# A gated cross-attention and expert block on eight cores: the residual copied into PSUM, the key bias added to the keys, other banks for the second maxima

**Profiler page.** How to read it: one execution, slowest core, us unless ns; L and a number is a source line. 1 busy time by engine, 2 the same in 40 slices (tenths; PEclk the granted TensorE clock), 3 DMA queues, 4 the chain that set the end, 5 groups by cost and what they waited for, 6 DMA issues and landing times.

```text
span 34.3 us, 833 instructions; the slowest of 8 cores (33.3 to 34.3 us)
## 1 busy us (share of the span) xinstructions
PE 28.5 (83%) x302; PEld 19.1 (56%) x302; DVE 21.6 (63%) x80; ACT 16.5 (48%) x42; POOL 10.6 (31%) x26
## 2 busy tenths in 40 slices
PE   1999999999999895947999999999980999989000
PEld 1333098885374512325956398979750999668000
DVE  0890298661299859992733917269899799886400
ACT  0096001649088955969800089740569449800000
POOL 3500026499600049400055000730008950281000
PEclk9999999999999999999999999999999999999998
DMA  0028960079800000000000000000000000000220
GB/s 0 0 51 270 369 166 5 0 176 402 337 4 0 0 0 0 0 19 0 0 0 0 0 0 0 19 0 10 0 0 0 0 0 0 0 0 0 77 74 2
DMA packets 1299, 1.70 MB, mean 50 GB/s; under 512 B 144, under 2 KB 1040, under 8 KB 1296
## 3 DMA queue, kind: packets, MB, share of 16 engines
q1 hardware_dynamic: 1008, 1.32, 12.4%
q10 hardware_dynamic: 288, 0.34, 2.7%
HBM read 1.52 MB, written 0.13 MB: 48 GB/s over the span
## 4 chain that ended last, share of the span: by engine, by line
PE 72%; DVE 10%; ACT 7%; issue 3%; DVEq 0%
PE ps L515 10%; PE ps L471 7%; PE ps L439 7%; PE ps L449 6%; PE ps L434 6%; PE ps L476 5%; PE ps L492 4%; PE ps L421 4%; PE ps L508 3%; DVE act_w L711 3%; PE ps L482 3%; PE ps L487 2%; PE ps L444 2%; PE ps L427 2%; ACT probsT L338 2%
## 5 line engine op out<-in xcount | busy, mean ns | idle before, releaser
L639 DVE TENSOR_REDUCE neg_max<-ps 128x4 f32<-128x512 f32 x8 | 5.1, 684 | 1.8 <-PE ps L439 1.8
L338 ACT ACTIVATE probsT<-ps 128x512 f32<-128x512 f32 x8 | 4.1, 604 | 3.0 <-PE ps L456 3.0
L515 PE MATMUL ps<-const-bfloat16-1.0 128*128 128x512 bf16 x8 | 3.6, 625 | 0.8 <-PEq L860 0.8
L471 PE MATMUL ps<-probsT,keys 128*32 128x128 f32 x64 | 3.3, 279 | 0.7 <-ACT probsT L338 0.7
L434 PE MATMUL ps<-ident,mask_add 128*128 128x512 bf16 x8 | 3.2, 425 | 0.1
L356 ACT ACTIVATE relu<-ps 128x512 f32<-128x512 f32 (+1 forms) x4 | 1.9, 489 | 2.8 <-PE ps L492 2.8
L476 PE MATMUL ps<-probsT,ones_pad 128*32 128x128 f32 x64 | 3.2, 273 | 0.0
L492 PE MATMUL ps<-x1cT,up_sb 128*128 128x128 f32 x24 | 3.2, 275 | 0.0
L276 POOL TENSOR_TENSOR q_only<-qT,first_sb 128x512 f32<-128x512 f32 x2 | 2.1, 1039 | 3.3 <-DVE max L650 3.3
L258 POOL TENSOR_TENSOR rstd<-var_eps,power 128x1 f32<-128x1 f32 x2 | 1.1, 570 | 6.3 <-DVE var_eps L666 6.3
L326 ACT ACTIVATE ps<-mask_add 128x512 f32<-128x512 bf16 x5 | 2.9, 597 | 0.3 <-DVE neg_max L639 0.3
(11 more groups left out here) (108 smaller groups left out, 57.6 us busy)
## 6 DMA issues: line engine op xcount, KB each, us to landing
up_sb<-up_w SPq DMA_DIRECT2D x1, 384.0 KB, 3.6
down_sb<-down_w SPq DMA_DIRECT2D x1, 384.0 KB, 4.2
x_mask_sb<-x_mask SPq DMA_DIRECT2D x2, 128.0 KB, 3.6
first_sb<-first_w ACTq DMA_DIRECT2D x1, 200.0 KB, 3.6
wo_sb<-wo_w SPq DMA_DIRECT2D x1, 136.0 KB, 4.0
qk_sb<-qk_w ACTq DMA_DIRECT2D x1, 128.0 KB, 4.1
out<-x SPq DMA_DIRECT2D x2, 64.0 KB, 1.5
```

Of the source, the lines that this page charges most:

```text
L338: act_e.activation(probsT[:, j, g, :, :].rearrange("p i q -> p (i q)"), second(j, g), ACT.Exp)\
L471: pe.matmul(ps[i * QUAD:(i + 1) * QUAD, at:at + P], keys[:, j, tile:tile + QUAD], probsT[:, j, g, i, :], start=(g == 0), stop=False, tile_ ...
L515: pe.matmul(bank(3), nc.const_aps.tensor(1.0, [P, P], BF16), nc.const_aps.tensor(1.0, [P, BANK], BF16), start=True, stop=True)
L639: dve.tensor_reduce(neg_max[:, j, g * IN_GROUP:(g + 1) * IN_GROUP], first(j, g).rearrange("p (i k) -> p i k", k=P), AX.X, ALU.max, negate= ...
```

**Old kernel.**

| | us |
|---|---|
| time, median of 3 runs (lowest, highest) | 36.24 (36.14, 36.35) |
| time of the profiled execution | 36.32 |
| span of its slowest core (all cores) | 34.3 (33.3 to 34.3) |
| TensorE busy | 28.5 (83%) |
| VectorE busy | 21.6 (63%) |
| ScalarE busy | 16.5 (48%) |
| GpSimd busy | 10.6 (31%) |
| TensorE's share of the chain that ended last | 72% |

**Reference program.**

```python
x = x + tanh(g_xattn) * attention(value=ctx, key=ctx, query=layernorm(x), mask)   # 16 heads of 8, S = 128
x = x + tanh(g_ffn) * experts(layernorm(x))
# attention: q, k, v = projections + bq, bk, bv
scores = where(mask == 0, -1e9, einsum('bhqd,bhkd->bhqk', q, v) / sqrt(8))
out = einsum('bhqk,bhkd->bhqd', softmax(scores), k) @ Wo.T + bo
# experts: sigmoid scores, top 2 of 4 in the better of two groups, normalised, times 2.5
routed = einsum('tei,ehi,te->th', relu(x @ up)**2, down, weights)
shared = relu(x @ shared_up.T)**2 @ shared_down.T                                 # width 256
```

**Patch.**

- `residual` put the centred input plus a bias into both banks by four products on TensorE. Now ScalarE copies `xb` and `xbT` there (`seed_sums`), TensorE adds only the router's 8 columns (`route_residual`), and the projection's centred form `wall_c` is made by GpSimd from the folded weights and their column means.
- The key bias is added by VectorE where the keys are placed (`place_keys`), in place of ScalarE's copy and of a product of the bias with the folded weights (`bo_ps`).
- The second batch's maxima are transposed into bank 2 instead of bank 7. Its mask is seeded in two banks by VectorE, where before one was seeded by VectorE and one by TensorE (`put_mask_T(1, SEEDED)`).
- The folding product `wall_ps` has 10 columns instead of 136. The order of ScalarE's seeds for the first batch and of the sums on TensorE changes. `copy_x1` no longer adds the mean, since `xb` holds it. The input `wo_w` grows from 272 to 529 columns.

```diff
+        centre = sb("centre", [P, P])
+        side = sb("side", [P, SIDE])
...
-        wall = sb("wall", [P, P + NAT])
-        bo_all = sb("bo_all", [P, 1])
+        wall = sb("wall", [P, P + SIDE])
+        wall_c = sb("wall_c", [P, P])
+        bo_gated = sb("bo_gated", [P, 1])
+        bo_rows = sb("bo_rows", [P, P])
+        xb = sb("xb", [P, LOCAL, NAT])
...
-        ident = frame[:, 0:P]
-        neg_gate = frame[:, P:NAT]
-        centre = frame[:, NAT:NAT + P]
+        neg_gate = side[:, 0:EXPERTS]
+        neg_bo = side[:, EXPERTS:EXPERTS + 1]
+        neg_mean = side[:, EXPERTS + 1:SIDE]
+        wall_mean = wall[:, P + SIDE - 1:P + SIDE]
 
         k_ps = bank(6, 0, LOCAL * P)
-        gate_ps = bank(4, P, EXPERTS)
-        wall_ps = bank(4, 2 * P, NAT)
-        bo_ps = bank(1, 0, 1)
+        gate_ps = bank(4, P, EXPERTS + 1)
+        wall_ps = bank(4, 2 * P, SIDE)
...
         def maxT_ps(j):
-            n = (3, 7)[j]
+            n = (3, 2)[j]
...
+            pool.wait_ge(s_keys, LOCAL)
             only_queries(0)
+            pool.wait_ge(s_bo_rows, 1)
+            pool.wait_ge(s_q_scaled, LOCAL)
+            pool.tensor_tensor(xb[:, :, 0:P], x_mask_sb[:, :, 0:P].bitcast(F32),
+                               bo_rows[:, :].unsqueeze(1).to_broadcast([P, LOCAL, P]), ALU.add).then_inc(s_xb, 1)
             pool.wait_ge(s_max16, 1)
             only_queries(1)
-            pool.wait_ge(s_tanh, 1)
-            pool.wait_ge(s_wo, 16)
-            pool.tensor_scalar(wall[:, 0:P], wo_c("woT"), tanh_g[:, 0:1], None, ALU.mult).then_inc(s_woT, 1)
+            pool.wait_ge(s_gate, 1)
+            pool.tensor_scalar(bo_gated[:, :], neg_bo, tanh_g[:, 0:1], None, ALU.mult).then_inc(s_bo, 1)
             pool.wait_ge(s_bo, 1)
             pool.wait_ge(s_xcT, 2)
-            pool.tensor_scalar(xbT[:, :, :], xcT[:, :, :], bo_all[:, 0:1], None, ALU.add).then_inc(s_xbT, 1)
+            pool.tensor_scalar(xbT[:, :, :], xcT[:, :, :], bo_gated[:, 0:1], None, ALU.subtract).then_inc(s_xbT, 1)
+            pool.tensor_scalar(wall[:, 0:P], wo_c("woT"), tanh_g[:, 0:1], None, ALU.mult).then_inc(s_woT, 1)
+            pool.wait_ge(s_woT, 1)
+            pool.wait_ge(s_wall, 1)
+            pool.tensor_scalar(wall_c[:, :], wall[:, 0:P], wall_mean, None, ALU.add).then_inc(s_wall_c, 1)
...
-            def copy_keys(j):
-                heads = "p (g i d) -> p g i d"
-                where = keys[:, j, :].rearrange("p (g c) -> p g c", g=GROUPS)[:, :, 0:P]\
-                    .rearrange("p g (i c) -> p g i c", c=QUAD)[:, :, :, 0:HEAD_DIM]
-                act_e.activation(where, k_ps[:, j * P:(j + 1) * P].rearrange(heads, g=GROUPS, d=HEAD_DIM), ACT.Copy)\
-                    .then_inc(s_keys, 1)
+            def seed_sums(j):
+                act_e.wait_ge(s_xb, 1)
+                act_e.wait_ge(s_probs, GROUPS * (j + 1))
+                act_e.activation(nat_ps(j), xb[:, j, :], ACT.Copy).then_inc(s_nat_seed, 1)
+                act_e.wait_ge(s_xbT, 1)
+                act_e.activation(cT_ps(j), xbT[:, j, :], ACT.Copy).then_inc(s_cT_seed, 1)
...
-            act_e.wait_ge(s_k_ps, 1)
-            act_e.wait_ge(s_zero_keys, 1)
-            copy_keys(0)
-            copy_keys(1)
+            act_e.wait_ge(s_wo, 16)
+            act_e.wait_ge(s_tanh, 1)
+            act_e.activation(bo_rows[:, :], wo_c("bo_rows"), ACT.Copy, scale=tanh_g[:, 0:1]).then_inc(s_bo_rows, 1)
             copy_xcT(1)
             copy_rstd(1)
-            act_e.activation(neg_gate, gate_ps, ACT.Copy, scale=-1.0).then_inc(s_gate, 1)
-            seed_mask_T(0, 0)
+            act_e.activation(side[:, 0:EXPERTS + 1], gate_ps, ACT.Copy, scale=-1.0).then_inc(s_gate, 1)
             act_e.wait_ge(s_wall_ps, 1)
-            act_e.wait_ge(s_tanh, 1)
             act_e.activation(wall[:, P:], wall_ps, ACT.Copy, scale=tanh_g[:, 0:1]).then_inc(s_wall, 1)
             add_query_bias(1)
-            seed_mask_T(0, 1)
-            seed_mask_T(0, 2)
+            for g in range(SEEDED):
+                seed_mask_T(0, g)
             act_e.wait_ge(s_maxT_ps, 1)
             act_e.activation(maxT[:, 0, :], maxT_ps(0), ACT.Copy).then_inc(s_maxT[0], 1)
             seed_mask_T(1, 0)
             seed_mask_T(1, 1)
             for g in range(GROUPS):
                 exponentials(0, g)
+            seed_sums(0)
             for g in range(GROUPS):
                 exponentials(1, g)
             router_exp(0)
+            seed_sums(1)
...
-            def residual(j):
-                pe.matmul(nat_ps(j), xbT[:, j, :], frame[:, 0:NAT], start=True, stop=False)
-                pe.matmul(cT_ps(j), centre, xbT[:, j, :], start=True, stop=False)
+            def route_residual(j):
+                pe.wait_ge(s_nat_seed, j + 1)
+                pe.matmul(nat_ps(j, P, EXPERTS), xbT[:, j, :], neg_gate, start=False, stop=False, skip_group_check=True)
 
             def project_out(j):
                 pe.wait_ge(s_attn, j + 1)
-                pe.matmul(nat_ps(j), attnT[:, j, :], wall[:, 0:NAT], start=False, stop=True).then_inc(s_nat, 1)
-                pe.matmul(cT_ps(j), wall[:, NAT:], attnT[:, j, :], start=False, stop=True).then_inc(s_cT_ps, 1)
+                pe.matmul(nat_ps(j), attnT[:, j, :], wall[:, 0:NAT], start=False, stop=True, skip_group_check=True)\
+                    .then_inc(s_nat, 1)
+                pe.wait_ge(s_cT_seed, j + 1)
+                pe.matmul(cT_ps(j), wall_c[:, :], attnT[:, j, :], start=False, stop=True, skip_group_check=True)\
+                    .then_inc(s_cT_ps, 1)
...
+            pe.wait_ge(s_neg_mean, 1)
+            pe.matmul(wall_ps, wo_c("wo"), side[:, :], start=True, stop=True).then_inc(s_wall_ps, 1)
...
             subtract_max(0)
             sum_over_keys(0, 0)
+            sum_over_keys(0, 1)
+            pe.wait_ge(s_probs, 3)
             transpose_max(1)
-            pe.wait_ge(s_probs, 2)
-            pe.wait_ge(s_woT, 1)
-            pe.matmul(bo_ps, wall[:, 0:P], first_c("bk"), start=True, stop=True).then_inc(s_bo_ps, 1)
-            sum_over_keys(0, 1)
             sum_over_keys(0, 2)
-            pe.wait_ge(s_maxT[1], 1)
-            put_mask_T(1, SEEDED)
             sum_over_keys(0, 3)
             pe.wait_ge(s_q_only, 2)
             pe.wait_ge(s_seed, SEEDED + 2)
-            pe.wait_ge(s_seed_dve, 1)
+            pe.wait_ge(s_seed_dve, 2)
             for g in range(GROUPS):
                 second_scores(1, g)
+            pe.wait_ge(s_maxT[1], 1)
             subtract_max(1)
             pe.wait_ge(s_xbT, 1)
-            residual(0)
+            route_residual(0)
+            pe.wait_ge(s_wall_c, 1)
             project_out(0)
             for g in range(GROUPS):
                 sum_over_keys(1, g)
-            residual(1)
+            route_residual(1)
...
+            def place_keys(j):
+                heads = "p (g i d) -> p g i d"
+                where = keys[:, j, :].rearrange("p (g c) -> p g c", g=GROUPS)[:, :, 0:P]\
+                    .rearrange("p g (i c) -> p g i c", c=QUAD)[:, :, :, 0:HEAD_DIM]
+                dve.tensor_tensor(where, k_ps[:, j * P:(j + 1) * P].rearrange(heads, g=GROUPS, d=HEAD_DIM),
+                                  wo_c("bk_rows").rearrange(heads, g=GROUPS, d=HEAD_DIM), ALU.add).then_inc(s_keys, 1)
+
+            def seed_mask_T(j, g):
+                dve.tensor_copy(second(j, g).rearrange("p (i q) -> p i q", q=P),
+                                mask_add[:, j, :].unsqueeze(1).to_broadcast([P, IN_GROUP, P])).then_inc(s_seed_dve, 1)
...
+            dve.wait_ge(s_wo, 16)
+            dve.wait_ge(s_zero_keys, 1)
+            dve.wait_ge(s_k_ps, 1)
+            for j in range(LOCAL):
+                place_keys(j)
...
+            for g in range(2, GROUPS):
+                seed_mask_T(1, g)
             dve.wait_ge(s_maxT_ps, 2)
             dve.tensor_copy(maxT[:, 1, :], maxT_ps(1)).then_inc(s_maxT[1], 1)
-            dve.tensor_copy(second(1, 2).rearrange("p (i q) -> p i q", q=P),
-                            mask_add[:, 1, :].unsqueeze(1).to_broadcast([P, IN_GROUP, P])).then_inc(s_seed_dve, 1)
-            dve.wait_ge(s_bo_ps, 1)
-            dve.wait_ge(s_tanh, 1)
-            dve.scalar_tensor_tensor(bo_all[:, :], first_c("bo"), tanh_g[:, 0:1], bo_ps, ALU.mult, ALU.add).then_inc(s_bo, 1)
             invert(0)
             divide(0)
...
-            dve.wait_ge(s_wo, 16)
...
```

More of the change, by code:

```diff
@@ L42 @@
 NAT = P + EXPERTS
+SIDE = EXPERTS + 2
 ROW = PAD + EXPERTS + PAD + 2
@@ L57 @@
 FIRST_COLS, FIRST_WIDTH = columns((
-    ("ctx", LOCAL * P), ("wv", P), ("bq", 1), ("bv", 1), ("bk", 1), ("bo", 1), ("gates", 2),
+    ("ctx", LOCAL * P), ("wv", P), ("bq", 1), ("bv", 1), ("gates", 2),
     ("head_scale", IN_GROUP), ("head_rows", IN_GROUP), ("pad", 2)))
 QK_COLS, QK_WIDTH = columns((("wq", P), ("wk", P)))
-WO_COLS, WO_WIDTH = columns((("wo", P), ("woT", P), ("gate", EXPERTS), ("gate_b", EXPERTS)))
+WO_COLS, WO_WIDTH = columns((("wo", P), ("woT", P), ("gate", EXPERTS), ("bo", 1), ("gate_b", EXPERTS),
```

(41 more changed lines are left out.)

**Forecast.** It took TensorE's instruction order, with short ScalarE waits, to bound the kernel from first scores to the second batch's key sums. Earlier scores and exponentials move the end 1.0 us: 36.24 - 1.0, about 35.2 us, range 34.8 to 35.8.

**Outcome.** The edit saved 3.0% of the run time.

The changed kernel is faster: the ratio to the kernel before is 0.9697, with a 95% interval of 0.9626 to 0.9768. On the median of before, 36.24 us, that is 35.14 us. The profiled execution took 35.12 us with a span of 33.3 us; before it took 36.32 us with 34.3 us. All four executions of the changed kernel took 35.06, 35.12, 36.51 and 36.65 us, those of the kernel before 36.14, 36.24, 36.35 and 36.82 us.

A forecast was written before the change was run, and what follows sets the result against it.

The forecast's parts named there:

- The fold's wait: TensorE's 0.40 us wait between the two first scores for ScalarE's fold; 0.15 us of it counted as gained.
- TensorE's order between the second scores: Bias product (0.17 us), mask (0.32) and waits leave TensorE; second batch's scores about 0.85 us earlier, 0.15 "among it excluded".
- The residual: TensorE's residual products, 0.43 us in natural order, about half that centred, become copies in ScalarE's idle 2.78 us; not fully additive.
- the router's exponential: On ScalarE behind the second batch's exponentials; to begin near 21.1 instead of 22.12, moving the end by the same 1.0 us.
- The second pair of copies: ScalarE's copies behind the router's exponential, about 0.65 us, said to fall mostly in slack.
- The fall of TensorE's clock to half: More TensorE gaps halve the granted clock for the last stretch, about 4 us of pieces, near 39 us; slower given 0.03.
- The longer weights: The longer weights' load at the start of the kernel; claimed to land before they are read, no size given.

**Why the prediction was right, and where a term was off.**

**The main cause.** TensorE does less, and is interrupted less, between the second scores of the two batches. The stretch from the first key sum to the second batch's scores fell from 2.88 to 2.30 us, over half of the 1.03 us by which the body of the kernel (from a core's first scores to its end) became shorter. The parts, each undone or added alone in the changed kernel, with the delay that reached the end:

| part | us |
|---|---|
| bank of the second maxima, last mask off TensorE | 0.41 |
| fold of 10 columns instead of 138 | 0.22 |
| residual copied by ScalarE | 0.21 |
| bias product gone, beside the transpose as before | 0.17 |
| sum | 1.01 |

The sum is within 0.02 us of 1.03. The rest of the change (the key bias on VectorE, the order of ScalarE's seeds, `wall_c` on GpSimd) was not undone alone, and the sum leaves no more than 0.02 us for it. The time fell by 3.0% (interval 2.3 to 3.7%), 1.10 us of 36.24, and the forecast was 35.2 us, 1.0 less. Its terms were off both ways and cancelled: too much for TensorE's order, too little for the fold and the residual. So that the total fits is in part luck.

**The fold's wait was predicted to give 0.15 of its 0.40 us; it gave 0.22.** The prediction let the whole wait go and took most of it back, since ScalarE's three seeds would hold back the copy of the transposed maxima. Neither came so. A wait of 0.19 us stayed, as a fold of 10 columns still takes 0.27 us on ScalarE, where 136 took 0.37. And the seeds held nothing back that can be seen: they took 1.62 us and ended at 12.76, just as the transposed maxima came, and the copy began 0.27 us behind the start of the transpose (12.45 and 12.72), as before (12.68 and 12.95). With the fold made wide again alone, the 0.22 us came back whole.

**TensorE's order between the second scores was predicted to give 0.85 us beyond the fold's 0.15; it gave 0.58.** (If the prediction's 0.85 is meant to hold the 0.15, the term is 0.70, and still too large.) With the fold the second scores came 0.80 us earlier, and the second batch's exponentials began at 19.03, not near 18.9. I took the mask as 0.32 and the bias product as 0.17, and filled the rest, 0.36, with waits on VectorE's copy of the maxima. There was no such wait: the chain before runs from the first key sum to the second scores without a gap. What a product between the sums costs is its row plus a break: the first half of the next sum takes 0.36 instead of 0.22 us. The mask's row of 0.32, put back alone, was thus worth 0.41: 0.14 more for the break, 0.05 less for a wait on the second exponential that the changed order had brought. The bias product costs 0.17 us beside another product of its form and 0.40 in a break of its own. The same mistake made me expect 0.4 us of the bank and the masks alone in the kernel before, where they gave 0.18, because the transpose moved into a break of its own.

The rows carry the form of each product: 128\*128 for mask, bias and transpose, 128\*32 for the sums. The Trainium skill, TensorEngine Tiling (Array Packing), section Tiling Modes, Key Properties, says: "Changing tiling mode (not just tile) drains the TensorE". By that rule a lone product between sums of another tiling pays twice and one beside its like pays nothing more, and the runs agree, with 0.40 against 0.17 us. The change between float32 and bfloat16 does not make the break: beside the bfloat16 transpose the float32 bias product took 0.17 us, and alone between float32 sums 0.31. Nor does a semaphore: before, the weights of the transpose and of the mask were loaded only after 0.20 us of idle time in which they waited for nothing that the profile shows, and those of the bias product behind the transpose at once. That the drain is the mechanism was not shown by itself; that the number of breaks is what counts was.

**The residual was predicted to add little beyond what ScalarE's exponentials let through; the limit was right, and its share was a fifth of the gain.** Before, the router's exponential stood 0.23 us behind the others and waited for GpSimd's `rstd`. With the residual's products back on TensorE this wait of 0.23 us was back and the end came 0.21 us later. The forecast gave about 0.1 us to it (exponentials 0.9 earlier, the router's 1.0). The router's exponential was predicted near 21.1 and began at 21.11, freed at once by the end of the second batch's exponentials (21.09) and by GpSimd's `rstd` (21.08). A faster residual alone could bring no more. From there VectorE goes on with gaps of no more than 0.1 us to the second batch's attention and TensorE to its projection, so the end came earlier by about as much as the router's exponential (1.03 and 1.00), as predicted.

**The second pair of copies was predicted to fall in slack, and did.** The first up products came 1.32 us earlier but the end only 1.03, since the second batch's projection waits for the attention from VectorE (0.43 us idle on the weight loads ahead of it). With both batches' residual products put back the up products came 0.52 us later, 0.31 of it by the second batch's, and the end no later than by the first batch's.

**The fall of TensorE's clock to half, the way to the other side, did not come.** The granted clock of the profiled execution is 0.991 to 1.0 on every core, as it was 0.993 to 1.0 before, although TensorE was busy for 81% of the span instead of 83%.

**The longer weights landed before they were read,** as predicted: issued at 1.6 us they took 5.5 us instead of 4.0, the first to read them did so at 8.06, and the slowest core began its first scores at 8.05 instead of 8.06 us. Whether they make a late core more frequent stays open, and it matters: of the executions with a span listed for each core, 15 of 25 with the longer weights have a late core and 7 of 26 with the shorter ones, 4 of these 7 in one kernel. With its late cores the changed kernel's median of four is 35.81 us, against 36.30 before, and the ratio above says nothing of this.

**What to carry to other kernels.**

Where small tiled products are interleaved with products of the whole array, count the breaks and not only the rows: put all odd products into one gap, and move a seed to another engine if that closes a gap. Price a change of order from a stretch with the same neighbours, for the duration of its row in the old place left out 0.09 us for the mask and 0.23 for the bias product here. With a start that varies from core to core, compare each stage by its distance from a common landmark on the same core: these distances agreed within 0.03 us, on all but two of the 64 cores profiled, where the times varied by 0.3 us and more.

**What was not expected of the hardware.**

A core that gets its first inputs late can lose more than the delay. In the profile of the kernel before with the bank and masks changed, core 5 began its first products at 5.53 us and its first scores at 10.00, 4.47 us later. In the changed kernel with the bank put back, core 0 began its first products even later, at 5.58, and its first scores at 8.33, 2.75 us later. The difference lies in the speed of the matmuls. First core 5 of the former, timeline:

```profile
5.53 1.22 PE L421 MATMUL ps<-first_sb 128*128 128x128 f32 x4 [1.19 <-DMA first_sb<-first_w]
...
8.46 1.06 PE L434 MATMUL ps<-ident,mask_add 128*128 128x512 bf16 x2
```

Then core 0 of the latter:

```profile
5.58 0.71 PE L438 MATMUL ps<-first_sb 128*128 128x128 f32 x4 [1.59 <-DMA first_sb<-first_w]
...
7.15 0.59 PE L451 MATMUL ps<-ident,mask_add 128*128 128x512 bf16 x2
```

The same products take up to twice as long on the one core, until past 9 us, while the profile lists a granted clock of 1.00 for both in every stretch of 2 us up to 12 us. They look like a halved clock nevertheless. In the changed kernel with a bias product between the key sums, core 1 was late too, and its rows are as long, but here a clock of 0.50 is listed (the first line is of the timeline, the second of the stretch from 8 to 10 us, where the granted clock is the third number from the end):

```profile
8.04 1.06 PE L451 MATMUL ps<-ident,mask_add 128*128 128x512 bf16 x2
8.00:10.00 2.00, 2.00 (x12) 1.37 (x9) 0.62 (x3) 0.95 (x3) 0.80 (x2) 0.50 0.92 361
```

So the listed clock can miss this phase, and the rows' durations show it. What decides between the two is open. The slow core of the first pair had run its eight warm-up products in 3.57 us and then stood idle for 1.19, the fast one had taken 3.22 and stood idle for 1.59. But with the residual back on TensorE a core of 3.57 and 1.06 us ran fast behind them. A slow core of this kind, with the 0.41 us of the body, made the 36.79 us of the profiled execution of the kernel with the bank put back; its other three executions left no profile.
